# Normalising node chunks inside the last recurrent sweep of a graph network

### Which function is being tuned?

```python
# N = 12500 nodes, E = 200000 edges, D = 32
h = jnp.maximum(_layernorm(x, axis=-1), 0.0)
x = x + _L0_gnn_ref(h, W, b, src, dst)
h = jnp.maximum(_layernorm(x, axis=-1), 0.0)
x = x + _L1_gnn_ref(h, edge_attr_32, src, dst, ...)   # the layer with the recurrent sweeps
h = jnp.maximum(_layernorm(x, axis=-1), 0.0)           # the normalisation that the change moves
x = x + _L2_gnn_ref(h, edge_attr_32, eps, src, dst)
h = jnp.maximum(_layernorm(x, axis=-1), 0.0)
x = x + _L3_gnn_ref(edge_index, h)

# inside _L1_gnn_ref
for _ in range(6):
    msg = jnp.einsum('ei,eio->eo', out[src], w_e)
    agg = jax.ops.segment_sum(msg, dst, num_segments=n_nodes) + conv_bias
    h = _gru_cell(jax.nn.relu(agg), h, gru_wih, gru_whh, gru_bih, gru_bhh)
    out = h

def _layernorm(x, axis=-1, eps=1e-05):
    m = jnp.mean(x, axis=axis, keepdims=True)
    v = jnp.var(x, axis=axis, keepdims=True)
    return (x - m) / jnp.sqrt(v + eps)
```

### What was edited?

The last recurrent sweep normalises its chunks.

The block after the loop goes away, and the loop of three pairs becomes a loop of two pairs followed by two sweeps written out. In the last of them each chunk, once updated, is added to the residual and centred, and its squares are summed. After each fifth chunk one square root, one reciprocal, one scaling, one maximum with zero and one store serve five chunks. The sweep no longer stores its recurrent state itself, and its last store stands two steps later. One small addition to `eps_sb` goes to the first block of the program.

```diff
+            normed = kind == 1 and last_step_of_layer
+            if normed:
+                store_at = 8
...
-                        if c is not None:
+                        if batch_done(c):
+                            sp.wait_ge(n_hs, (c + 1) // ROOT_CHUNKS)
+                            sp.dma_start(feat_out[CN * (c + 1 - ROOT_CHUNKS):CN * (c + 1), :].rearrange(
+                                             "(k p b) d -> p k (b d)", p=P, b=CB),
+                                         in_batch(hcur, c).rearrange("p (k b) d -> p k (b d)", b=CB)).then_inc(n_fs, 16)
+                        elif c is not None and not normed:
...
-                            dve.tensor_tensor(hc, tc, c_hn[:, b, :, :], ALU.add).then_inc(n_hs, 1)
+                            if normed:
+                                link(dve.tensor_tensor(hc, tc, c_hn[:, b, :, :], ALU.add))
+                                link(dve.tensor_tensor(in_chunk(xcur, c), in_chunk(xcur, c), hc, ALU.add))
+                                centre(c)
+                            else:
+                                dve.tensor_tensor(hc, tc, c_hn[:, b, :, :], ALU.add).then_inc(n_hs, 1)
+                        c = chunk_at(s, 5)
+                        if batch_done(c):
+                            cs_, hc = slice(CB * (c + 1 - ROOT_CHUNKS), CB * (c + 1)), in_batch(hcur, c)
+                            dve.wait_ge(n_av, from_scalar(c) + 3)
+                            link(dve.reciprocal(rstd[:, cs_], rstd[:, cs_]))
+                            link(dve.tensor_tensor(hc, hc, rstd[:, cs_, None].to_broadcast([P, CB * ROOT_CHUNKS, D]),
+                                                   ALU.mult))
+                            dve.tensor_scalar(hc, hc, 0.0, None, ALU.max).then_inc(n_hs, 1)
...
+                            c = chunk_at(s, 4)
+                            if batch_done(c):
+                                cs_ = slice(CB * (c + 1 - ROOT_CHUNKS), CB * (c + 1))
+                                act.wait_ge(n_va, 2 * c + 2)
+                                act.activation(rstd[:, cs_], rstd[:, cs_], ACT.Sqrt, bias=ln_eps[:, 0:1], scale=1.0 / D
+                                               ).then_inc(n_av, 1)
...
-            with nc.Fori(0, STEPS // 2, hint_back_edge=True) as _pair:
+            with nc.Fori(0, STEPS // 2 - 1, hint_back_edge=True) as _pair:
                 dense_sweep(1, feat2, feat)
                 dense_sweep(1, feat, feat2)
-
-            with nc.Block() as block:
-                @block.vector
-                def _(dve):
-                    link = Chain(dve, m_ch)
-                    link(dve.tensor_tensor(xcur[:, :, :], xcur[:, :, :], hcur[:, :, :], ALU.add))
-                    link(dve.tensor_scalar(eps_sb[:, :], eps_sb[:, :], 1.0, None, ALU.add))
-                    norm(dve, link, 1)
-                    dve.memset(mean[:, 0:1], 0.0).then_inc(m_st, 1)
...
-                @block.sync
-                def _(sp):
-                    store_whole(sp, feat2, 1)
-            close(node_sems)
+            dense_sweep(1, feat2, feat)
+            dense_sweep(1, feat, feat2, last_step_of_layer=True)
             dense_sweep(2, feat2, feat)
```

More of the change, by code:

```diff
@@ L36 @@
 CN = P * CB
+ROOT_CHUNKS = 5
 ROW_PERIOD = 8
@@ L1035, in in_chunk, with dense_sweep @@
             return t[:, CB * c:CB * c + CB, :]
-        def dense_sweep(kind, feat_in, feat_out):
+        def dense_sweep(kind, feat_in, feat_out, last_step_of_layer=False):
             lag = 3 if kind == 1 else 1
@@ L1047, in dense_sweep, with from_scalar, batch_done, in_batch @@
             store_at = {0: 8, 1: 6, 2: 3, 3: 2}[kind]
+            normed = kind == 1 and last_step_of_layer
+            if normed:
+                store_at = 8
+            n_to_scalar = 2 if normed else 1
+            def from_scalar(c):
+                return 2 * c + (c // ROOT_CHUNKS if normed else 0)
+            def batch_done(c):
+                return normed and c is not None and c % ROOT_CHUNKS == ROOT_CHUNKS - 1
+            def in_batch(t, c):
+                return t[:, CB * (c + 1 - ROOT_CHUNKS):CB * (c + 1), :]
             turned_at = {0: (1, 4), 1: (0,), 2: (), 3: ()}[kind]
@@ L1118, in _ @@
                         sp.wait_ge(e_st[b], 16 * len(range(b, G, 2)))
-                    sp.wait_ge(n_fs, 16 * NCH)
+                    sp.wait_ge(n_fs, 16 * (NCH // ROOT_CHUNKS if normed else NCH))
                 @block.gpsimd
@@ L1257, in node_stage1 @@
                             dve.wait_ge(n_mc, c + 1)
-                            dve.wait_ge(n_av, 2 * c + 1)
+                            dve.wait_ge(n_av, from_scalar(c) + 1)
                             link(dve.tensor_tensor(c_hn[:, b, :, :], c_rz[:, b, :, 0:D], c_hn[:, b, :, :], ALU.mult))
@@ L1263, in node_stage1 @@
                             b, hc, tc = c % 2, in_chunk(hcur, c), in_chunk(tmp, c)
-                            dve.wait_ge(n_av, 2 * c + 2)
+                            dve.wait_ge(n_av, from_scalar(c) + 2)
                             link(dve.tensor_tensor(tc, hc, c_hn[:, b, :, :], ALU.subtract))
                             link(dve.tensor_tensor(tc, tc, c_rz[:, b, :, D:2 * D], ALU.mult))
-                            dve.tensor_tensor(hc, tc, c_hn[:, b, :, :], ALU.add).then_inc(n_hs, 1)
+                            if normed:
[12 more added lines that the diff above has]
+                            dve.tensor_scalar(hc, hc, 0.0, None, ALU.max).then_inc(n_hs, 1)
                     def node_stage2(s):
@@ L1542, in node_functions @@
                             if c is not None:
-                                act.wait_ge(n_va, c + 1)
+                                act.wait_ge(n_va, n_to_scalar * c + 1)
                                 act.activation(c_hn[:, c % 2, :, :], c_hn[:, c % 2, :, :], ACT.Tanh).then_inc(n_av, 1)
+                            c = chunk_at(s, 4)
[4 more added lines that the diff above has]
+                                               ).then_inc(n_av, 1)
                     for s in range(last_step + 1):
@@ L1595, in _ @@
                     dve.tensor_tensor(bias_ih[:, 0:2 * D], bias_ih[:, 0:2 * D], bias_hh[:, 0:2 * D], ALU.add)
+                    dve.tensor_scalar(eps_sb[:, :], eps_sb[:, :], 1.0, None, ALU.add)
                     norm(dve, link, 1)
@@ L1632, in bass_gnn @@
             dense_sweep(0, feat, feat2)
-            with nc.Fori(0, STEPS // 2, hint_back_edge=True) as _pair:
+            with nc.Fori(0, STEPS // 2 - 1, hint_back_edge=True) as _pair:
                 dense_sweep(1, feat2, feat)
                 dense_sweep(1, feat, feat2)
-            with nc.Block() as block:
-                @block.vector
-                def _(dve):
-                    link = Chain(dve, m_ch)
-                    link(dve.tensor_tensor(xcur[:, :, :], xcur[:, :, :], hcur[:, :, :], ALU.add))
-                    link(dve.tensor_scalar(eps_sb[:, :], eps_sb[:, :], 1.0, None, ALU.add))
-                    norm(dve, link, 1)
-                    dve.memset(mean[:, 0:1], 0.0).then_inc(m_st, 1)
-                @block.scalar
-                def _(act):
-                    root(act, 1)
-                @block.sync
-                def _(sp):
-                    store_whole(sp, feat2, 1)
-            close(node_sems)
+            dense_sweep(1, feat2, feat)
+            dense_sweep(1, feat, feat2, last_step_of_layer=True)
             dense_sweep(2, feat2, feat)
```

### What did one profiled run look like?

One profiled execution on the slowest core, in us unless ns is written; L12 is line 12 of the kernel. 1 busy time (PEld: TensorE's weight loads), 2 busy tenths in 40 slices (PEclk: granted clock), 3 DMA queues, 4 the chain that ended last, 5 costly groups with the idle time before them and its releaser, 6 DMA issues. The chain is left out here.

```text
span 17926.3 us, 383264 instructions
## 1 busy us (share of the span) xinstructions
PE 13312.1 (74%) x105838; PEld 9694.1 (54%) x105838; DVE 7341.6 (41%) x14846; ACT 6239.6 (35%) x17806; POOL 13103.3 (73%) x13855
## 2 busy tenths in 40 slices
PE   4777788888888888888888888888888433333333
PEld 3666566665666566665666566656666333333333
DVE  2111255554555455554555455545555322221111
ACT  0111155554554455544555455544555100000000
POOL 4777677776777677777777677767777677777777
PEclk9999999998999899998999899999999655555555
DMA  2222222222222222222222222222222111111111
GB/s 73 83 83 83 76 70 71 71 72 64 71 71 70 66 69 72 71 68 66 72 70 71 64 71 72 71 66 69 72 70 71 38 31 31 31 25 17 17 17 17
DMA packets 983032, 1091.10 MB, mean 61 GB/s; under 512 B 517469, under 2 KB 829672, under 8 KB 980904
## 3 DMA queue, kind: packets, MB, share of 16 engines
q1 hardware_dynamic: 500856, 734.87, 13.2%
q0 software_dynamic: 442848, 227.62, 8.6%
q10 hardware_dynamic: 37200, 103.86, 1.6%
HBM read 919.58 MB, written 145.58 MB: 59 GB/s over the span
## 5 line engine op out<-in xcount | busy, mean ns | idle before, releaser
L1127 POOL DMA_INDIRECT xg<-feat,src_idx x12314 | 11657.6, 947 | 4159.2 <-issue 3978.6
L1321 PE MATMUL bank<-xm,ehg 128*128 128x384 f32 x18756 | 7018.4, 534 | 1443.3 <-DVE xm L1160 1443.0
L1160 DVE SCALAR_TENSOR_TENSOR xm<-bank,rank_t,xg 128x384 f32<-128x384 f32 x9378 | 5453.2, 613 | 2643.9 <-PE bank L1321 1410.9
L1321 PEld LDWEIGHTS bank<-xm,ehg 128*128 128x128 f32 x18756 | 3838.5, 209 | 4145.5 <-issue 1164.1
L1496 ACT ACTIVATE gb<-bank 128x384 f32<-128x384 f32 x9378 | 4598.4, 492 | 3278.3 <-PE bank L1321 3214.1
L1382 PE MATMUL bank<-xg,gb 128*128 128x32 f32 x6252 | 1390.3, 401 | 2442.3 <-DVE xg L1189 1238.8
L1382 PEld LDWEIGHTS bank<-xg,gb 128*128 128x128 f32 x6252 | 1357.1, 331 | 2489.4 <-issue 2198.9
L1127 POOL DMA_INDIRECT gb<-feat,src_idx x1525 | 1443.1, 946 | 580.1 <-issue 461.3
L1471 ACT ACTIVATE cp<-bank 128x32 f32<-128x32 f32 (+1 forms) x471 | 93.2, 198 | 4800.7 <-PE bank L1389 3992.4
L1340 PE MATMUL bank<-gb,w 128*32 128x120 f32 x60288 | 1749.3, 268 | 6.8 <-ACT tp L1513 6.8
L1504 ACT ACTIVATE sx<-bank 32x36 f32<-32x36 f32 (+1 forms) x3768 | 704.2, 187 | 2535.7 <-PE bank L1351 2502.0
(11 more groups left out here) (178 smaller groups left out, 5667.9 us busy)
## 6 DMA issues: line engine op xcount, KB each, us to landing
ehg<-ehid SPq DMA_DIRECT2D x942, 640.0 KB
rows_in<-feat SPq DMA_DIRECT2D x21888, 0.1 KB
xg<-feat,src_idx POOLq DMA_INDIRECT x12314
rows_in<-feat ACTq DMA_DIRECT2D x7296, 0.1 KB
ehid<-ehg ACTq DMA_DIRECT2D x157, 640.0 KB
eft<-in_ef_t SPq DMA_DIRECT2D x157, 160.0 KB
ehg<-in_ef_e SPq DMA_DIRECT2D x157, 160.0 KB
gb<-feat,src_idx POOLq DMA_INDIRECT x1525
```

Source lines behind the costliest of these rows:

```text
L1127: pool.indirect_dma_start(out=xe[:, g % 4, j, 0:D], out_offset=None, in_=feat_in[:, :], in_offset=bass.IndirectOffsetOnAxis(ap=src_idx[:, ...
L1160: dve.scalar_tensor_tensor(xm[:, t % 4, :].rearrange("p (i w) -> p i w", w=W), ps[7][:, None, 0:W].to_broadcast([128, D, W]), rank_t[:, t: ...
L1321: pe.matmul(ps[t % 3][:, 0:D * W], lhsT=ehg[:, b, KF * j:KF * j + KF], rhs=xm[:, t % 4, :], start=True, stop=True).then_inc(e_pt, 1)
```

### How long did it take before?

| | us |
|---|---|
| time, median of 3 runs (lowest to highest) | 17903.16 (17895.3 to 17908.28) |
| the profiled execution's own time | 17928.15 |
| its span in the trace | 17926.3 |
| one recurrent sweep, the sixth (12044 to 14024) | 1980 |
| busy in the span: TensorE matmuls | 13312.1 (74%) |
| busy in the span: GpSimd | 13103.3 (73%) |
| busy in the span: VectorE | 7341.6 (41%) |
| busy in the span: ScalarE | 6239.6 (35%) |

### What happened to the run time?

About level: a run takes 0.16% more time than it did.

The kernel became slower by 0.16%: 17929.7 us against 17900.6 us, each the median of 20 runs, ratio 1.0016 with a 95% interval of 1.0010 to 1.0022. The profiled executions hide this (spans 17923.2 us after, 17926.3 before): the one of before took 17928.15 us, about 28 us above its median, with gathers at 947 ns each where after has 944. So stretches of the traces are compared, from the start of the sixth recurrent sweep on.

A forecast was written before the change was run, and what follows sets the result against it. GpSimd's gathers were taken to pace the recurrent sweeps. Exposed time of 3.9 + 5.7 = 9.6 us instead of 45.4 saves 35.8 us, less 1 us inside the sweep about 35 us: 17868 us, range 17852 to 17889.

The forecast's parts named there:

- the exposed tail: Behind the last recurrent sweep: time in which no gather runs falls from 45.4 to 9.6 us, saving 35.8 us.
- The last chunk's ending: After the last sweep's final update: the last chunk's centring and last batch's scaling, up to the store, take 3.9 us.
- the store with what follows it: From the last batch's store to the next sweep's first operation: 5.7 us for five chunks.
- the work inside the sweep: In the last recurrent sweep: centring, root and scaling of four of five batches fall into spare time, about 1 us.
- the gathers set the pace: In the recurrent sweeps: GpSimd's 12314 gathers at 947 ns pace them, while TensorE and VectorE have spare time.
- The counter-case: Last sweep: longer VectorE work delays TensorE 2 us at each of 25 chunks; with slower unrolled starts, 17940 us; slower 0.04.
- The straight-line code: Last two sweeps written out: expected to move no more than a few microseconds; the counter-case had slower starts there.
- the class "within 0.2%": Whole kernel: time after the change within 0.2% of before, chance 0.49; faster by over 0.2% had 0.47.

### Why was the prediction wrong?

- **The main cause.** The normalisation behind the last recurrent sweep was replaced by work and a wait inside it, at the head of VectorE's steps, ahead of the operand tiles that TensorE needs next. The sixth recurrent sweep grew from 1976.1 to 2035.3 us, 59.2 us, against 35.2 us saved behind it; the kernel went from 17900.6 to 17929.7 us, and in a second session from 17931.0 to 17961.0. With the same operations moved behind the tiles and the root used one step later, the sweep lasted 1982.1 us and the kernel took 17903.2 us where before took 17927.0 on the same chip.

- **Right: the exposed tail.** It was forecast that the 45.4 us between the last update and the next sweep would shrink to 9.6 us. It measured 10.2. The last chunk's ending, priced by that of another sweep, took the forecast 3.9 us; the store with what follows it, interpolated between one chunk and 25, took 6.3 us for 5.7.

- **Wrong: the work inside the sweep "falls into VectorE's and ScalarE's spare time", priced at about 1 us.** This is the step that failed: the term measured 59.2 us. No row was given for the spare time; the only figures for it were mean busy shares of the whole span (VectorE 41%, ScalarE 35%). At the head of a node step VectorE has just waited about 6 us for ScalarE and is already late, and the tiles for TensorE stand behind it in the same order of instructions. There, adding the residual and centring each chunk put 2.68 instead of 0.86 us ahead of the next tiles, and TensorE's waits for tiles grew from 237.3 to 301.3 us in the sweep. Moving only this work behind the tiles shortened the sweep by 31.1 us, or 1.2 us per chunk.

- **Not seen: the wait for the square root.** The forecast counted operations and not the new dependence. After each fifth chunk ScalarE takes a square root at the end of its step, behind its copies out of PSUM and a 1.28 us table load, and VectorE waited for it at the head of the next step: 7.53 us at the first of these batches, 30.3 us in all five. Before, VectorE used exactly this step to run ahead: 7.6 us from one step's start of tile work to the next one's, with the wait and 1.6 us of scaling 17.7. Using the root one step later removed the wait and shortened the sweep by 24.3 us. The Trainium skill, "Trainium Architecture — The Big Picture", section "What this means for kernel authors", says that the engines run independently unless a semaphore stands between them; the trace agrees, and this added one held VectorE four times for about 7.5 us.

- **Half right: the gathers set the pace.** Before, GpSimd waited for TensorE only 3.4 us in this sweep, and VectorE waited for gathered rows 38 times, 100.2 us in all, in the stretch from 12230 to 13985 us. With the change, from 12211 to 13998 us, that was down to 3.6 us: the reserve by which the products had kept up was used up. From about 12816 us of the trace on GpSimd was held up again and again for want of a free buffer, 48.2 us in the sweep. With the work behind the tiles and the root used one step later it was 1.5 us.

- **The counter-case came nearest, with too small a chance.** The forecast named longer chained work at the head of the node steps, 2 us at each of 25 chunks, ending at 17940 us, and gave slower by over 0.2% only 0.04. The place was right and the size too large for that work (1.2 us per chunk); the wait for the root was not in it. The straight-line code that it joined to it played no part: with the last two sweeps written out and nothing else changed the kernel took 17931.0 us against 17927.0, no difference within the interval. That the measured 0.16% lies in the class "within 0.2%", which had 0.49, is luck: 59 us lost and 35 won happen to leave 24 in the traces and 29 in the times, which no sum of the forecast held.

### What carries over to other kernels?

An engine's idle share does not say that work can be put anywhere in its order: look at what waits behind the place of insertion, and at how late the engine already is there. Put side work behind the operations that another engine waits for (31.1 us here), and where the time allows it use another engine's result a step after it is produced, not at the head of the next step (24.3 us here). Count the new waits of a change as well as its operations.

### What was not expected of the hardware?

- A table switch of ScalarE took 1.28 us and nothing visible besides: the copy before it ended at 12574.18, the load ran from 12574.20 to 12575.48, and the root began at 12575.50. The Trainium skill, "ScalarE: Activation LUTs", section "What ACT_TABLE_LOAD costs", gives about 1283 ns for the load, which this trace matches, and 1380 ns of drain beside it; here the measured gaps of 0.02 us decide.
- The kernel before took 17900.6 us in one session and 17927.0 and 17931.0 on two chips later, a spread as large as the effect studied. It is not only one of chips: the kernel with the root used one step later ran from 17910.9 to 17943.8 us on one chip. Why is open; in the traces the gathers differ, at 944 or 946 to 947 ns on the mean.
